# A token map loaded from GpSimd's queue, an earlier start of the expert part, and two changes in the order of VectorE's work

**Profile.** The page is one execution under the profiler, slowest core; times in us unless marked ns, Lnnn a source line. Parts: engine busy times, 40 slices in busy tenths (PEclk is TensorE's granted clock), DMA queues, the critical chain, the costliest instruction groups (busy, mean ns, idle before and its releaser), DMA issues.

```text
span 5189.6 us, 66376 instructions; the slowest of 8 cores (5098.5 to 5189.6 us)
## 1 busy us (share of the span) xinstructions
PE 4428.8 (85%) x22290; PEld 1863.8 (36%) x22290; DVE 1779.4 (34%) x2751; ACT 2042.1 (39%) x2309; POOL 825.5 (16%) x876
## 2 busy tenths in 40 slices
PE   5978899999009899989999999999899899988874
PEld 2322332222002222444444444454444444553221
DVE  1255777651000000222222322323322223224897
ACT  1555677999009899211111111111111111113985
POOL 0000000000310100121121121121211211222331
PEclk8988999999559999999999999999999999999997
DMA  9999999999789800375575665755765756786885
GB/s 180 158 165 167 162 163 132 134 121 114 78 68 116 170 13 16 129 236 191 192 259 190 221 228 188 238 200 189 242 208 199 241 194 204 233 262 224 263 262 178
DMA packets 271712, 924.40 MB, mean 178 GB/s; under 512 B 38896, under 2 KB 51616, under 8 KB 215584
## 3 DMA queue, kind: packets, MB, share of 16 engines
q0 software_dynamic: 160960, 675.81, 57.0%
q1 hardware_dynamic: 110432, 244.33, 15.9%
HBM read 967.69 MB, written 240.72 MB: 233 GB/s over the span
## 4 chain that ended last, share of the span: by engine, by line
PE 54%; DMA 19%; another core or an unknown queue 12%; DVE 5%; issue 4%; POOL 2%; ACT 2%; SPq 1%; DVEq 0%; ACTq 0%; POOLq 0%
PE pM L909 20%; PE pM L891 19%; PE pAv L790 8%; DMA w2b<-w 7%; PE pS L777 5%; DMA w1b<-w 4%; DMA W<-w1b,wix 4%; ACT ex L961 1%; POOL map L681 1%; DMA W<-w2b,wix 1%; SPq L578 1%; PE pS L812 1%; PE pS L829 1%; DMA aX<-x 1%
## 5 line engine op out<-in xcount | busy, mean ns | idle before, releaser
L961 ACT ACTIVATE ex<-pS 128x1024 bf16<-128x1024 f32 x2048 | 1932.5, 1072 | 2910.8 <-PE pS L777 2833.8
L790 PE MATMUL pAv<-ex,VA 128*65 128x512 bf16 x4096 | 1293.3, 402 | 365.4 <-DVE asm L1222 364.8
L891 PE MATMUL pM<-xT,W 128*128 128x256 bf16 (+1 forms) x6912 | 1156.2, 328 | 127.1 <-DMA W<-w1b,wix 63.4
L909 PE MATMUL pM<-W,hT 128*128 128x512 bf16 x4992 | 1098.0, 379 | 7.4 <-DMA W<-w2b,wix 5.8
L891 PEld LDWEIGHTS pM<-xT,W 128*128 128x128 bf16 x6912 | 672.0, 100 | 604.0 <-issue 149.9
L777 PE MATMUL pS<-bQ,KT 64*128 64x512 bf16 x4096 | 797.4, 393 | 94.0 <-ACT ex L961 82.4
L1254 DVE TENSOR_SCALAR hT<-pM,cB 128x256 bf16<-128x256 f32 (+1 forms) x864 | 518.4, 602 | 822.2 <-PE pM L891 738.8
L909 PEld LDWEIGHTS pM<-W,hT 128*128 128x128 bf16 x4992 | 485.2, 98 | 593.0 <-issue 12.3
L790 PEld LDWEIGHTS pAv<-ex,VA 128*65 128x65 bf16 x4096 | 309.3, 111 | 898.1 <-issue 866.8
L777 PEld LDWEIGHTS pS<-bQ,KT 64*128 64x128 bf16 x4096 | 220.2, 93 | 892.5 <-issue 886.8
L1263 DVE TENSOR_TENSOR oS<-pM,cB 128x512 f32<-128x512 f32 x156 | 107.9, 692 | 1038.6 <-PE pM L909 1032.2
(11 more groups left out here) (123 smaller groups left out, 1441.6 us busy)
## 6 DMA issues: line engine op xcount, KB each, us to landing
w1b<-w POOLq DMA_DIRECT2D x64, 1024.0 KB, 43.1
w2b<-w POOLq DMA_DIRECT2D x64, 1024.0 KB
o<-oS SPq DMA_DIRECT2D x156, 256.0 KB
aX<-x SPq DMA_DIRECT2D x64, 512.0 KB, 33.8
lgX<-x SPq DMA_DIRECT2D x32, 512.0 KB, 27.4
bnc<-asm SPq DMA_DIRECT2D x64, 256.0 KB
sRd<-rd SPq DMA_DIRECT2D x64, 256.0 KB
sA<-bnc SPq DMA_DIRECT2D x32, 512.0 KB
```

The costliest lines, as they stand in the source:

```text
L790: inst = t.matmul(pAv[hh][0:65, :], VA[hp][:, c0:c0 + 65], ex[n % 4][:, 512 * hh:512 * hh + 512], start=(u == 0), stop=(u == 31))
L891: inst = t.matmul(pM[b][:, 0:T], W1[w % 4][:, ((f % 4) * 8 + dc) * 128:((f % 4) * 8 + dc + 1) * 128], xT[:, dc * 512:dc * 512 + T], start= ...
L909: inst = t.matmul(pM[b][:], hT[:, f * 512 + st * 128:f * 512 + (st + 1) * 128], W2[w % 6][:, fc * 512:(fc + 1) * 512], start=(f == 0), sto ...
L961: b_ex.bump(s.activation(ex[n % 4][:], pS[n % 2][:], AF.Exp, scale=0.125), 1)
```

**Old kernel.**

| what | value |
|---|---|
| median of 3 runs | 5189.11 us (5153.45 to 5454.86) |
| profiled execution, its own time | 5191.19 us |
| its span in the trace (slowest core, core 3) | 5189.6 us |
| spans of the 8 cores | 5098.5 to 5189.6 us |
| TensorE matmul busy | 4428.8 us, 85% |
| ScalarE busy | 2042.1 us, 39% |
| VectorE busy | 1779.4 us, 34% |
| GpSimd busy | 825.5 us, 16% |

**Computes.**

```python
xn = layernorm(x)
# attention: 16 heads of 64; keys and values are 4096 given rows
q, k, v = relu(xn @ Wq.T + bq), relu(keys @ Wk.T + bk), relu(values @ Wv.T + bv)
a = softmax(q @ k.T / 8) @ v            # per head
a = transpose(a, (0, 1, 3, 2)).reshape(q.shape)
s = a + xn
# 8 experts (1024 -> 4096 -> 1024), the best two of each token
logits = xn @ Wr.T + br
w = softmax(top2(logits))
o = sum over the two e of w[e] * (relu(xn @ W1[e].T + b1[e]) @ W2[e].T + b2[e])
g = silu(layernorm(xn + o) * gamma + beta)
y = x + s * g
```

**Patch.** The step `ml` moves from SyncE's queue to GpSimd's, and from unit 864 to the gate of the expert part, behind `gate_w`. The expert part begins at unit 1360 instead of 1440. The copy of the attention sums (`ae`) is put into the list ahead of the riders of its unit, and some riders move by one to three units. The tail's 32 tiles are spread so that 26 of them, instead of 31, take the time of the last 300 units. The rest replaces numbers by names (`NXB`, `NCF`) of the same value.

```diff
-U_MOE = 1440
+U_MOE = 1360
...
     def at(n, *ev):
+        if ev[0] in ("lb", "lg") and n % 32 < 3:
+            n += 3 - n % 32
         ride.setdefault(n, []).append(ev)
...
-            at(b + j, "bn", i)
-            at(b + 8 + j, "xn", i)
+            at(b + 3 + j, "bn", i)
+            at(b + 11 + j, "xn", i)
...
-            at(b + 14 + 2 * j, "tr", i)
-            at(b + 23 + 2 * j, "q", G, j)
-        at(b + 5, "rsg", G)
-        at(b + 36, "stq", G)
+            at(b + 16 + 2 * j, "tr", i)
+            at(b + 24 + 2 * j, "q", G, j)
+        at(b + 8, "rsg", G)
+        at(b + 37, "stq", G)
...
-    at(RT + 120, "ml")
...
+        top = n + 1 if two else n
+        if top >= 33 and (top - 33) % 32 == 0:
+            ends((top - 33) // 32)
         flush()
         for ev in ride.get(n, []):
             EV.append(ev)
-        top = n + 1 if two else n
-        if top >= 33 and (top - 33) % 32 == 0:
-            ends((top - 33) // 32)
 
     def ends(k):
         put("ae", k)
-        after(1, "sta", k)
+        after(2, "sta", k)
...
-        if n == U_MOE - 40:
+        if n == U_MOE - 44:
             put("gate_w")
+            put("ml")
             put("bb", 0)
...
-    fper = (NU - n + 0.0) / 31
+    fper = (NU - n + 0.0) / 26
...
-                elif kind == "ml":
-                    s.wait_ge(c_sct.h, 16 * 64)
-                    c_ml.bump(s.dma_start(
-                        out=mpx[:, 0:4 * NPAIR].rearrange("p (x s) -> p x s", s=4),
-                        in_=d_map[0:512 * NPAIR].rearrange("(x p s) one -> p x (s one)", p=128, s=4)), 16)
-                    c_ml.bump(s.dma_start(
-                        out=mpx[:, 4 * NPAIR:].rearrange("p (x s) -> p x s", s=2),
-                        in_=d_map[512 * NPAIR:].rearrange("(x p s) one -> p x (s one)", p=128, s=2)), 16)
...
+                elif kind == "ml":
+                    g.wait_ge(c_sct.h, 16 * 64)
+                    c_ml.bump(g.dma_start(
+                        out=mpx[:, 0:4 * NPAIR].rearrange("p (x s) -> p x s", s=4),
+                        in_=d_map[0:512 * NPAIR].rearrange("(x p s) one -> p x (s one)", p=128, s=4)), 16)
+                    c_ml.bump(g.dma_start(
+                        out=mpx[:, 4 * NPAIR:].rearrange("p (x s) -> p x s", s=2),
+                        in_=d_map[512 * NPAIR:].rearrange("(x p s) one -> p x (s one)", p=128, s=2)), 16)
```

More of the change, by code:

```diff
@@ L31 @@
 NLX = 4
+NXB = 4
 CAST_A = 100
+NCF = 4
 NF = 6
@@ L135, in steps @@
             i = 4 * G + j
-            at(b + j, "bn", i)
-            at(b + 8 + j, "xn", i)
+            at(b + 3 + j, "bn", i)
+            at(b + 11 + j, "xn", i)
+            if i < 32:
+                at(b + 12 + j, "stx", i)
             if i + NAX < 64:
-                at(b + 14 + j, "ldx", i + NAX)
-            if i < 32:
-                at(b + 14 + j, "stx", i)
-            at(b + 14 + 2 * j, "tr", i)
-            at(b + 23 + 2 * j, "q", G, j)
-        at(b + 5, "rsg", G)
-        at(b + 36, "stq", G)
+                at(b + 13 + j, "ldx", i + NAX)
+            at(b + 16 + 2 * j, "tr", i)
+            at(b + 24 + 2 * j, "q", G, j)
+        at(b + 8, "rsg", G)
+        at(b + 37, "stq", G)
     for i in range(32):
@@ L441, in build_program @@
     cWv = at("cWv", [128, 4096], BF16, a + 8 * KB)
-    lgX = [at(f"lgX{i}", [128, 1024], F32, a + 4 * KB * i) for i in range(NLX)]; a += 16 * KB
+    lgX = [at(f"lgX{i}", [128, 1024], F32, a + 4 * KB * i) for i in range(NLX)]; a += 4 * KB * NLX
     aX = [at(f"aX{i}", [128, 1024], F32, a + 4 * KB * i) for i in range(NAX)]
@@ L448, in build_program @@
     junk = at("junk", [128, 1024], BF16, a); a += 2 * KB
-    xnb = [at(f"xnb{i}", [128, 1024], BF16, a + 2 * KB * i) for i in range(4)]; a += 8 * KB
+    xnb = [at(f"xnb{i}", [128, 1024], BF16, a + 2 * KB * i) for i in range(NXB)]; a += 2 * KB * NXB
     xnT = at("xnT", [128, 4096], BF16, a); a += 8 * KB
@@ L491, in build_program @@
         c_kl = sems("c_kl", 2); c_vl = sems("c_vl", 2)
-        c_x = sems("c_x", NAX); c_xs = sems("c_xs", 4); c_qs = sems("c_qs", 2)
+        c_x = sems("c_x", NAX); c_xs = sems("c_xs", NXB); c_qs = sems("c_qs", 2)
         c_wr = sem("c_wr"); c_lx = sems("c_lx", NLX); c_z = sem("c_z")
-        c_cast = sems("c_cast", 4); c_sct = sem("c_sct"); c_ml = sem("c_ml")
+        c_cast = sems("c_cast", NCF); c_sct = sem("c_sct"); c_ml = sem("c_ml")
         c_bq = sems("c_bq", 4); c_as = sem("c_as")
@@ L518, in own, with stored @@
             return i // 8, i % 8
+        def stored(q, lim):
+            return 16 * len(range(q, lim, NXB))
         @blk.sync
@@ L536, in _ @@
                     s.wait_ge(a_xn.h, i + 1)
-                    c_xs[i % 4].bump(s.dma_start(out=d_xn[i * 128:(i + 1) * 128, :], in_=xnb[i % 4][:]), 16)
+                    c_xs[i % NXB].bump(s.dma_start(out=d_xn[i * 128:(i + 1) * 128, :], in_=xnb[i % NXB][:]), 16)
                 elif kind == "stq":
@@ L603, in _ @@
                     if j == 0:
-                        for q in range(4):
-                            s.wait_ge(c_xs[q].h, 32 * (hp + 1))
+                        for q in range(NXB):
+                            s.wait_ge(c_xs[q].h, stored(q, 8 * (hp + 1)))
                     for hh in range(2):
@@ L668, in _ @@
                     e, part = q // 16, q % 16
-                    if q >= 4:
-                        g.wait_ge(c_cast[q % 4].h, 16 * (q // 4))
+                    if q >= NCF:
+                        g.wait_ge(c_cast[q % NCF].h, 16 * (q // NCF))
                     dst, src = (d_w1b, d_w1) if part % 2 == 0 else (d_w2b, d_w2)
@@ L673, in _ @@
                     cols = slice(1024 * (part // 2 % 4), 1024 * (part // 2 % 4) + 1024)
-                    c_cast[q % 4].bump(g.dma_start(out=dst[rows, cols], in_=src[rows, cols]), 16)
+                    c_cast[q % NCF].bump(g.dma_start(out=dst[rows, cols], in_=src[rows, cols]), 16)
                 elif kind == "sct":
@@ L687, in _ @@
                         g.wait_ge(c_ml.h, 32)
-                        for j in range(4):
-                            g.wait_ge(c_xs[j].h, 16 * 8)
+                        for j in range(NXB):
+                            g.wait_ge(c_xs[j].h, stored(j, 32))
                     if y >= 4:
@@ L703, in _ @@
                         g.wait_ge(c_qs[j].h, 16 * 8)
-                    for j in range(4):
-                        g.wait_ge(c_cast[j].h, 16 * (NCAST // 4))
+                    for j in range(NCF):
+                        g.wait_ge(c_cast[j].h, 16 * (NCAST // NCF))
                 elif kind == "w1":
@@ L838, in _ @@
                         inst = t.transpose(pMb[b][:, dc * 128:(dc + 1) * 128],
-                                           xnb[i % 4][:, dc * 128:(dc + 1) * 128], cIdB[:])
+                                           xnb[i % NXB][:, dc * 128:(dc + 1) * 128], cIdB[:])
                     f_m.bump(inst, 1)
@@ L1172, in _ @@
                     v.wait_ge(a_rs.h, i // 4 + 1)
[L1173 to L1177, removed]
+                    if i >= NXB:
+                        v.wait_ge(f_m.h, mi[("tr", i - NXB)] + 1)
+                        if i - NXB < 32:
+                            v.wait_ge(c_xs[i % NXB].h, 16 * (i // NXB))
+                    a_xn.bump(v.tensor_scalar(xnb[i % NXB][:], aX[i % NAX][:], mvA[:, 2 * i:2 * i + 1],
                                               rsA[:, i:i + 1], ALU.subtract, ALU.mult), 1)
```

**Predicted.** The prediction took the casts and the weight loads to bound the expert part's start once the stop of attention goes. Its terms: 5189 - 265 + 74 - 5 + 10 = about 5003 us, range 4945 to 5065 us in 8 cases of 10.

**Outcome.** Faster: a run takes 3.3% less time than it did.

The changed kernel took 5071.35 us (median of 4 runs, 4999.97 to 5256.98) against 5182.92 us before (median of 4 runs). The ratio is then 0.9674, with a 95% interval of 0.9591 to 0.9756: faster by 3.3%.

What follows compares the result with a forecast made beforehand.

Steps and rivals of the forecast that it cites:

- attention no longer stops: Middle of the span: no exponential starts from 1300 to 1540 us; with the map load on GpSimd this stop goes.
- The expert part starts earlier by 265 us: Start of the expert part: first tokens at about 1835 us, expert part there instead of at 2100 us.
- the casts then bind: Before the expert part: casts run to about 1760 us, weight loads to 1826 us, after unit 1360 at 1737 us.
- TensorE waited 61 to 75 us for the first tokens: Before the first tokens: a new wait of TensorE of some 100 us.
- attention run through this stretch at 0.95 us a unit: Attention from 1300 us: 460 units at 0.95 us each, so unit 1360 comes at 1737 us.
- The 80 units moved behind the gate: Inside the expert part, where TensorE is the limit: they come back as 80 x 0.92 = 74 us.
- Copies of the sums ahead of the riders: Attention: earlier copies of the sums gain 5 us; before the gate the casts set the time.
- The tail loses 10 us: Tail: slower spread makes units faster but leaves some five more tiles behind the last unit, 10 us lost.

**Why the prediction was right.**

The main cause of the gain is that attention no longer stops for some 260 us. In the kernel before, SyncE's in-order queue reached the load of the token map at unit 864, waited there for the scatters (240.6 us in one wait on core 3), and held the stores of the attention sums behind it; a copy of the sums by VectorE waited for such a store (295.0 us on core 3), and TensorE for the copy (266.6 us in one wait). With the load moved alone the kernel took 4981.49 us, in one run, against 5149.53 us, a ratio of 0.967, the ratio of the whole change (0.9674, 0.9591 to 0.9756); with the load put back alone in the changed kernel the ratio is 1.0024, and the wait is there again (219.4 us). And it is the place, not the engine: on SyncE's queue, but at unit 1316, after the scatters, the load made no stop, and the ratio is 0.964.

The prediction gave 5003 us, between 4945 and 5065; the two runs that the ratio goes by took 4999.97 and 5008.63 us (the median of all four, 5071.35 us, lies 6 us above that range). Its terms came to 186 us, and the means over the cores of the profiled executions differ by 183 us (-257, +54, +20). Point by point, against these means:

- The expert part starts earlier by 265 us, at about 1835 us: it was 257 us, at 1823 us. (The prediction counted from 2100 us and 1443 units done there; on core 3, from which its rows come, it was 2094 us and 1440 units, which changes little.) That the casts then bind held on half of the cores: on cores 4 to 7 TensorE waited 61 to 75 us for the first tokens (predicted about 100), and on core 5 the last cast landed at 1778 us and the tokens at 1824.5 us. On cores 0 to 3 attention itself was late. The prediction let attention run through this stretch at 0.95 us a unit; on core 3 exponentials came some 12 us apart between 1381 and 1492 us instead. That cores 0 to 3 start at about the predicted time all the same (1815 to 1862 us, against 1795 to 1823 us on cores 4 to 7) is luck: a delay that the prediction did not have ended there at about the time at which the tokens landed.
- The 80 units moved behind the gate come back as 74 us: against the kernel before, the expert part grew by 54 us (2629 to 2683), and with the expert part alone put back to unit 1440 it shrank by 89 us (to 2594). The size was about right. But it began only 39 us later there, and the ratio was 0.9709 (0.963 to 0.9788): the earlier start is worth nothing that can be measured.
- Copies of the sums ahead of the riders, 5 us: not tried by itself. From 500 to 1300 us TensorE waited 19.4 us for these copies on core 3 against 42.4 us before, but 28.1 against 3.6 us for exponentials, and all this is ahead of the gate, where on half of the cores that time isn't what ends last.
- The tail loses 10 us: from the last expert matmul to the end the mean grew by 20 us (445 to 465), and with the spread over 31 put back it was 29 us shorter (436 against 465 on the same four cores). The mechanism was as told, with units 33 us shorter and the work behind them 56 us longer on the slowest cores; this term was too small.

What the chain of waits gave was enough for the prediction: one wait with a name, and behind it the next limit, the casts, which told for cores 4 to 7 how much of the 260 us would be left after the 80 units and the tail were paid.

One thing stays open: what held ScalarE between 1381 and 1492 us on core 3. The profile files it under another core or an unknown queue, or finds nothing waited for. It begins with the scatters. On cores 0 to 3 such waits between 1300 and 1560 us come to 71 to 102 us each, on cores 4 to 7 to 0 to 22 us; that the scatters make them is not shown.

**What to carry to other kernels.**

A queue worked through in order passes one step's wait on to every step behind it, here 240.6 us of it. So a load that waits for a late producer belongs behind the producer's landing in the list, and which engine issues it there mattered little here (ratios of 0.967 and 0.964). Before moving more work behind an earlier gate, look at what sets the gate then: here the casts did on four cores, and the 80 units moved bought an idle wait of 61 to 75 us on them. And spreading a tail more thinly pays only as long as what is left over at its end still hides behind something.

**What the runs showed of the hardware.**

The issue of the same small-piece load took 12.5 us on SyncE's queue and 1.2 us on GpSimd's, and yet neither showed in the kernel's time. The Trainium skill says, on the page "DMA: Bandwidth & Descriptors", section "Issuing engines are not separate DMA queues", that issuing from several engines only saves the sequencer's time to initiate the transfer, which is usually small relative to the transfer. The late load on SyncE agrees that the engine hardly matters for the time, though its issue of 12.5 us is no small part of the 39.0 us that the trace gives this load from issue to landing. The 219.4 us that the early one cost is not issue time but a wait in the queue.

Exponentials some 12 us apart, for about 110 us from the first scatters on, were not expected. On core 3 of the changed kernel the chain of waits shows them (start, length, what):

```profile
1387.33 11.61 another core or an unknown queue
1399.08 1.03 ACT ex L969
1400.11 13.36 issue
1413.58 1.02 ACT ex L969
1414.60 10.82 another core or an unknown queue
```

They keep to some cores: in the four profiles of the changed kernel, the map load moved alone, the start at unit 1440 and the late load on SyncE, cores 0 to 3 ran 145 to 177 exponentials from 1300 to 1540 us, and cores 4 to 7 ran 196 to 253. With the tail over 31 tiles' time cores 4 and 5 were slow too (132 and 138).

Through idle stretches the granted clock fell to the lower of its two levels (1.2 of 1.2 and 2.4 GHz) and came back: 0.52 from 1750 to 1800 us, when TensorE on core 5 of the changed kernel ran no matmul, 0.73 in the next 50 us, with 25 us of matmuls, and 1.00 from 1850 to 1900 us, with TensorE busy throughout.
